# The stages behind the experts, written batch by batch

### Which function is being tuned?

```python
x = x + tanh(g_xattn[0]) * perceiver_attention(ctx, layernorm(x))   # 16 heads
x = x + tanh(g_ffn[0])   * moe(layernorm(x))                        # 64 experts, top 8, capacity 64, one shared
x = x + tanh(g_xattn[1]) * context_attention(layernorm(x), ctx)
x = x + tanh(g_ffn[1])   * mixed_ffn(layernorm(x))

def context_attention(hc, hq):
    Sim = (hc @ w1)[:, :, None] + (hq @ w2)[:, None, :] + einsum(hc * w3, hq) + b_sim
    A = softmax(Sim, axis=2);  hq_hat = A @ hq
    Batt = softmax(max(Sim, axis=2), axis=1);  hc_bar = sum_i Batt_i hc_i      # one row for each batch
    return concat([hc, hq_hat, hc * hq_hat, hc * hc_bar]) @ W_qv + b_qv

def mixed_ffn(x):
    g = mean_s(relu(x @ gate_w1.T + gate_b1) @ gate_w2.T + gate_b2)            # 8 numbers for each batch
    mW1 = W1 + g . TW1;  mb1 = b1 + g @ Tb1;  mW2 = W2 + g . TW2;  mb2 = b2 + g @ Tb2
    return gelu(x @ mW1.T + mb1) @ mW2.T + mb2
```

### Which lines change?

Everything behind the last expert group is written as functions of the batch, and the calls are interleaved with batch 0 ahead. GpSimd normalises the four tiles of batch 1. The row means of the context attention are products of TensorE in place of weighted sums on VectorE. The bias rows `b_qv` and `b2` are added as products with a row of ones. The token order of the expert stage becomes the plain one, so that each scatter bank holds one batch. GpSimd:

```diff
+            for n, ready in ((1, "hc_ready"), (2, "z_ready")):
+                pool.wait_ge(sem("rstd_ready"), n)
+                for t in range(TILES, T):
+                    pool.tensor_scalar(ya[:, t, :], xs[:, t, :], mv[:, t, 0:1], rstd[:, t:t + 1],
+                                       ALU.subtract, ALU.mult).then_inc(sem(ready), 1)
```

ScalarE (the bodies of the functions are the former loops' with one batch each):

```diff
-            act.wait_ge(sem("scattered"), PG * G)
-            act.activation(outT[:, 0:512], bank(0), ACT.Copy).then_inc(sem("outT_ready"), 1)
-            root(2)
...
-            root(3)
...
-            act.wait_ge(sem("mb1_ready"), 1)
+            for b in range(B):
+                act.wait_ge(sem("scattered"), PG * (G - 1) + b + 1)
+                act.activation(outT[:, N * b:N * (b + 1)], bank(b), ACT.Copy).then_inc(sem("outT_ready"), 1)
...
+            root_half(2, 0)
+            act.wait_ge(sem("hcT_full"), 1)
+            act.activation(hcT[:, 0:N], bank(0), ACT.Copy).then_inc(sem("hcT_ready"), 1)
+            root_half(2, 1)
+            weigh(0)
+            weigh_batch(0)
+            save_turned(0)
+            weigh(1)
+            save_attended(0)
+            weigh_batch(1)
+            save_turned(1)
+            root_half(3, 0)
+            save_attended(1)
+            save_normed(0)
+            rectify(0)
+            root_half(3, 1)
+            save_normed(1)
+            rectify(1)
+            act.activation(gelu_warm[:, :], eps_t[:, :], ACT.Gelu_apprx_tanh)
```

VectorE:

```diff
-            norm_stream(2, "hc_ready", add_experts)
...
-            vo.mark(dve.tensor_scalar(row[:, :], small_at("b_qv_row"), tg[:, 1:2], None, ALU.mult))
-            vo.settle()
-            vo.mark(dve.tensor_tensor(xs[:, :, :], xs[:, :, :], row[:, :].unsqueeze(1).broadcast_to([P, T, D]), ALU.add))
...
-            for t in range(TILES):
-                for b in range(B):
-                    k = TILES * b + t
-                    if t:
-                        dve.wait_ge(sem("hce_ready"), B * (t - 1) + b + 1)
-                        ins = dve.scalar_tensor_tensor(out=hce[:, b, :], in0=ya[:, k, :], scalar=e8[:, k:k + 1],
-                                                       in1=hce[:, b, :], op0=ALU.mult, op1=ALU.add)
-                    else:
-                        ins = dve.tensor_scalar(hce[:, b, :], ya[:, k, :], e8[:, k:k + 1], None, ALU.mult)
-                    ins.then_inc(sem("hce_ready"), 1)
...
-            norm_stream(3, "z_ready", add_context)
...
+            def normalise_zero(n, ready):
+                dve.wait_ge(sem("std"), 2 * n - 1)
+                dve.wait_ge(sem("var"), 2 * n - 1)
+                vo.mark(dve.reciprocal(rstd[:, 0:TILES], std[:, 0:TILES]))
+                vo.settle()
+                for t in range(TILES):
+                    dve.tensor_scalar(ya[:, t, :], xs[:, t, :], mv[:, t, 0:1], rstd[:, t:t + 1], ALU.subtract, ALU.mult)\
+                        .then_inc(sem(ready), 1)
+            def invert_second(n):
+                dve.wait_ge(sem("std"), 2 * n)
+                dve.wait_ge(sem("var"), 2 * n)
+                dve.reciprocal(rstd[:, TILES:T], std[:, TILES:T]).then_inc(sem("rstd_ready"), 1)
...
+            add_experts(0)
+            measure_batch(0)
+            add_experts(1)
+            normalise_zero(2, "hc_ready")
+            measure_batch(1)
+            invert_second(2)
+            score(0)
+            find_best(0)
+            dve.wait_ge(sem("hcT_full"), 2)
+            dve.tensor_copy(hcT[:, N:2 * N], bank(1)).then_inc(sem("hcT_ready"), 1)
+            save_best(0)
+            save_spread(0)
+            normalise_weights(0)
+            score(1)
+            find_best(1)
+            fold_mean(0)
+            save_best(1)
+            multiply(0)
+            save_spread(1)
+            normalise_weights(1)
+            add_context(0)
+            measure_batch(0, lambda: fold_mean(1))
+            multiply(1)
+            normalise_zero(3, "z_ready")
+            add_context(1)
+            measure_batch(1)
+            blend_gates(0)
+            invert_second(3)
+            mix_biases(0)
+            add_up(0)
+            blend_gates(1)
+            mix_biases(1)
+            add_down(0)
+            add_up(1)
```

TensorE:

```diff
-            for p in range(PG):
-                scatter(G - 1, p, last=(p == PG - 1))
...
-            keep_clock(12)
-            turn_tiles(0, "hc_ready", "hcT_full", fill=7)
...
-            keep_clock(10)
-            turn_tiles(2, "z_ready", "zT_full", fill=6)
...
+            keep_clock(6, 2)
+            for b in range(B):
+                for p in range(PG):
+                    if b and p == 2:
+                        turn_out(0)
...
+                    for part in (ehi, elo):
+                        ins = pe.matmul(bank(b), part[:, p, :], give[p][:, N * b:N * (b + 1)], start=False,
+                                        stop=(p == PG - 1 and part is elo))
+                ins.then_inc(sem("scattered"), 1)
...
+            def batch_mean(b):
+                pe.wait_ge(sem("e8_ready"), b + 1)
+                pe.wait_ge(sem("negm_ready"), b + 1)
+                pe.matmul(small_bank(b)[:, 0:1], ones_f[:, :], es[:, b:b + 1], start=True, stop=True)
+                for t in range(TILES):
+                    ins = pe.matmul(small_bank(b)[:, 1:2], ya[:, TILES * b + t, :], e8[:, TILES * b + t:TILES * b + t + 1],
+                                    start=(t == 0), stop=(t == TILES - 1))
+                ins.then_inc(sem("hcb_full"), 1)
...
+            keep_clock(2)
+            turn_out(1)
+            keep_clock(8)
+            turn_batch(0, 0, "hc_ready", "hcT_full")
+            keep_clock(3)
+            similarities(0)
+            feature_bias(0)
+            turn_batch(1, 1, "hc_ready", "hcT_full")
+            turn_best(0)
+            similarities(1)
+            spread_best(0)
+            feature_bias(1)
+            turn_weights(0)
+            batch_mean(0)
+            attend(0)
+            turn_best(1)
+            features(0, hcT, wc[:, 0, :], "wc_ready")
+            features(0, hqh, wqv[:, 1, :], "hqh_ready")
+            spread_best(1)
+            features(0, f3, wqv[:, 2, :], "f3_ready", last=True)
+            turn_weights(1)
+            batch_mean(1)
+            attend(1)
+            features(1, hcT, wc[:, 1, :], "wc_ready")
+            features(1, hqh, wqv[:, 1, :], "hqh_ready")
+            turn_batch(0, 2, "z_ready", "zT_full")
+            features(1, f3, wqv[:, 2, :], "f3_ready", last=True)
+            gate(0)
+            keep_clock(4, 6)
+            gate_sums(0)
+            gate_rows(0)
+            pe.wait_ge(sem("tw_loaded"), 16 * TWL)
+            pe.wait_ge(sem("blend_ready"), 1)
+            mix(tw1, 0, 0, "mw1_full")
+            turn_batch(1, 3, "z_ready", "zT_full")
+            mix(tw2, 0, 1, "mw2_full")
+            gate(1)
+            up(0)
+            gate_sums(1)
+            gate_rows(1)
+            pe.wait_ge(sem("blend_ready"), 2)
+            mix(tw1, 1, 0, "mw1_full")
+            out_bias(0)
+            out_bias(1)
+            pe.wait_ge(sem("mw2_ready"), 1)
+            mix(tw2, 1, 1, "mw2_full")
+            up(1)
+            for b in range(B):
+                down(b)
```

More of the change, by code:

```diff
@@ L264, in flamingo_block @@
         wc = sb("wc", [P, B, D])
-        row = sb("row", [P, D])
         hsum = sb("hsum", [P, B])
@@ L788, in _, with weigh, weigh_batch @@
             over_groups(group)
-            act.wait_ge(sem("scattered"), PG * G)
-            act.activation(outT[:, 0:512], bank(0), ACT.Copy).then_inc(sem("outT_ready"), 1)
-            root(2)
             for b in range(B):
[L795 to L800, removed]
+                act.wait_ge(sem("scattered"), PG * (G - 1) + b + 1)
+                act.activation(outT[:, N * b:N * (b + 1)], bank(b), ACT.Copy).then_inc(sem("outT_ready"), 1)
+            def weigh(b):
+                act.wait_ge(sem("nmx_ready"), b + 1)
+                for t in range(TILES * b, TILES * (b + 1)):
+                    act.activation(aw[:, t, :], simc[:, t, :], ACT.Exp, bias=nmx[:, t:t + 1], accum_out=asum[:, t:t + 1])\
+                        .then_inc(sem("aw_ready"), 1)
+            def weigh_batch(b):
+                act.wait_ge(sem("negm_ready"), b + 1)
+                act.activation(e8[:, TILES * b:TILES * (b + 1)], mi[:, TILES * b:TILES * (b + 1)], ACT.Exp,
+                               bias=negm[:, b:b + 1], accum_out=es[:, b:b + 1]).then_inc(sem("e8_ready"), 1)
             def save_turned(b):
@@ L804, in save_turned, with save_attended, save_normed, rectify @@
                 act.activation(aT[:, N * b:N * (b + 1)], bank(5 + b)[0:M, :], ACT.Copy).then_inc(sem("aT_ready"), 1)
-            save_turned(0)
-            act.wait_ge(sem("negm_ready"), 1)
-            for b in range(B):
[L809 to L812, removed]
+            def save_attended(b):
                 act.wait_ge(sem("hqh_full"), b + 1)
```

(226 more changed lines are left out.)

103 lines of the change are left out of this document (11 added, 92 removed).

### Where does the old version spend its time?

The page is one execution under the profiler, slowest core; times in us unless marked ns, Lnnn a source line. Parts: engine busy times, 40 slices in busy tenths (PEclk is TensorE's granted clock), DMA queues, the critical chain, the costliest instruction groups (busy, mean ns, idle before and its releaser), DMA issues.

```text
span 458.8 us, 6956 instructions
## 1 busy us (share of the span) xinstructions
PE 427.9 (93%) x2527; PEld 288.6 (63%) x2527; DVE 300.8 (66%) x556; ACT 282.7 (62%) x502; POOL 225.7 (49%) x167
## 2 busy tenths in 40 slices
PE   8869999999999999999999999997589989789897
PEld 6646655665775775675676574675357767678536
DVE  6774865766666676586576677877578665396631
ACT  3655867776686786786777764242558887344331
POOL 7416449657757856866776686204467530000000
PEclk8979999999999999999999999999799999899999
DMA  7600001001011001101000100067468997600001
GB/s 212 198 1 18 2 0 42 1 25 41 2 29 43 3 29 40 23 9 42 30 3 23 31 1 30 0 138 172 133 197 243 256 272 171 124 1 1 1 0 46
DMA packets 21381, 30.20 MB, mean 66 GB/s; under 512 B 7523, under 2 KB 13925, under 8 KB 21349
## 3 DMA queue, kind: packets, MB, share of 16 engines
q1 hardware_dynamic: 19813, 26.63, 22.3%
q0 software_dynamic: 1536, 3.15, 2.8%
HBM read 28.28 MB, written 1.43 MB: 65 GB/s over the span
## 4 chain that ended last, share of the span: by engine, by line
PE 75%; DVE 12%; ACT 4%; issue 3%; POOL 3%; DMA 2%; DVEq 0%; POOLq 0%
PE psum L1397 15%; PE psum L1359 8%; PE psum L1385 8%; PE psum L1386 8%; PE psum L1602 6%; PE psum L1340 4%; PE psum L1411 3%; PE psum L1423 3%; POOL xr L559 3%; PE psum L1659 2%; PE psum L1764 2%; PE psum L1287 2%; PE psum L1798 2%; PE psum L1785 2%; PE psum L1313 1%
## 5 line engine op out<-in xcount | busy, mean ns | idle before, releaser
L611 ACT ACTIVATE pt<-psum 128x512 f32<-128x512 f32 (+1 forms) x160 | 93.5, 596 | 71.7 <-PE psum L1386 69.7
L922 DVE TENSOR_REDUCE nmax<-psum 128x1 f32<-128x592 f32 x128 | 96.1, 772 | 33.0 <-PE psum L1359 32.8
L521 POOL TENSOR_TENSOR psm<-psm,pt 128x1024 f32<-128x1024 f32 (+1 forms) x47 | 111.9, 2380 | 7.9 <-ACT pt L611 2.5
L1397 PE MATMUL psum<-pt,vv 128*64 128x512 f32 (+1 forms) x320 | 75.2, 598 | 0.0
L1359 PE MATMUL psum<-kk,qq 128*128 128x296 f32 x256 | 61.6, 322 | 6.3 <-ACT qq L639 3.6
L1385 PE MATMUL psum<-qq,kk 128*128 128x512 f32 (+1 forms) x160 | 66.3, 415 | 0.3 <-issue 0.3
L517 POOL TENSOR_TENSOR psm<-pt 128x1024 f32<-128x1024 f32 x16 | 38.0, 2376 | 58.1 <-ACT pt L611 58.1
L1386 PE MATMUL psum<-qlm,ko 68*128 68x512 f32 (+1 forms) x160 | 64.4, 403 | 0.0
L1359 PEld LDWEIGHTS psum<-kk,qq 128*128 128x128 f32 x256 | 44.9, 193 | 29.3 <-issue 17.3
L559 POOL DMA_INDIRECT xr<-rows,tok x32 | 35.3, 1103 | 26.3 <-DVE tok L1073 18.4
L1397 PEld LDWEIGHTS psum<-pt,vv 128*64 128x64 f32 (+1 forms) x320 | 21.4, 136 | 41.2 <-issue 36.8
(11 more groups left out here) (256 smaller groups left out, 719.9 us busy)
## 6 DMA issues: line engine op xcount, KB each, us to landing
wgu<-in_wgu_dram SPq DMA_DIRECT2D x8, 768.0 KB, 8.6
tw<-in_tw_dram SPq DMA_DIRECT2D x16, 256.0 KB, 6.7
queue<-places SPq DMA_DIRECT2D x16, 256.0 KB, 5.3
rsum<-shares SPq DMA_DIRECT2D x26, 128.0 KB, 2.9
wdn<-in_wdn_dram SPq DMA_DIRECT2D x8, 384.0 KB, 6.9
wx<-in_wqkv_dram SPq DMA_DIRECT2D x8, 192.0 KB, 3.2
xs<-in_x_dram SPq DMA_DIRECT2D x2, 256.0 KB, 3.5
wo<-in_wout_dram SPq DMA_DIRECT2D x8, 64.0 KB, 2.6
```

The costliest lines, as they stand in the source:

```text
L521: pool.tensor_tensor(psm[b][0:w, :, :], psm[b][0:w, :, :], pt[b][0:w, jt, :, :], ALU.add)\
L611: act.activation(pt[u % 2][0:w, jt, h, :], sbank[h][0:w, :], ACT.Exp, scale=SCALE)\
L922: dve.tensor_reduce(nmax[:, c % 2, r // TILES, r % TILES:r % TILES + 1], xb(c, j).rearrange("p (a n) -> p a n", a=2)[:, :, 0:KH], AX.XY, A ...
L1397: ins = pe.matmul(obank[DH * h:DH * (h + 1), :], vv[b][0:w, jt, DH * h:DH * (h + 1)], pt[b][0:w, jt, h, :], start=(jt == 0), stop=(jt == J ...
```

### How long did it take before?

| | |
|---|---|
| time, median of 3 runs (range) | 466.36 us (462.02 to 467.91) |
| profiled execution: its own time | 460.76 us |
| profiled execution: span of the core | 458.8 us |
| TensorE busy / VectorE / ScalarE / GpSimd | 427.9 / 300.8 / 282.7 / 225.7 us |
| mean granted clock of TensorE | 0.978 of full |
| last scatter begins / ends | 393.82 / 399.37 us |
| first mixing product of the weights begins | 434.00 us |

### What happened to the run time?

New time over old: 1.0062, so slower.

The changed kernel takes 466.6 us, the kernel before 464.02 us in the same 20 rounds (medians). The ratio is 1.0062 with a 95% interval of [1.0036, 1.0089]: about 2.9 us slower, where 457.5 us was forecast. The profiled execution has a span of 462.8 us at a mean granted clock of 0.967 (before: 458.8 us, 0.978).

What follows compares the result with a forecast made beforehand. A chain through every engine, ending in 22 us of TensorE alone, was taken as the bound. 11.2 us off, about 2 and 0.5 us given back: net about 8.7 us of 466.4, so 457.5 us, with 451 to 463 holding 8 times in 10.

Steps and rivals of the forecast that it cites:

- 11.2 us taken off the way to the first mixing product: From the last scatter to the first mix: what batch 1 adds there comes off the path, 11.2 us in sum.
- 2.5 us given back: About 2 us for batch 1's pieces inside TensorE's saturated block and 0.5 us for batch 0 queueing behind batch 1.
- a drop of the clock: Idle TensorE in the middle stages halves the clock for half the 22 us block: 11 us, near 469; over 2% slower: 0.05.
- batch 1's part of the second norm: Ahead of the first mix: comes off the path, worth about as much as the third norm's 2.9 us; both 5.8 us.
- the bias row: On VectorE ahead of the first mix: its 1.2 us goes.
- half of the exponentials: On ScalarE ahead of the first mix: half of 2.86 us of exponentials goes, 1.4 us.
- the scatter's clock: Scatter's middle, at half clock after a 2 us gap: seven fillers now bridge the gap, 1.5 us gained.
- batch 1's part of the third norm: Ahead of the first mix: lies 2.9 us behind the first batch's part and comes off the path.
- the Gelu table: Ahead of the first mix: its 1.3 us leaves the path, as it is now loaded behind the first gate sums.
- batch 0 standing behind steps of batch 1 in a queue: On ScalarE and VectorE: batch 0 sometimes queues behind batch 1's pieces, 0.5 us given back.
- Given back in the final block: TensorE's saturated last 22 us: batch 1's gate product, transposes and sums now stand inside it, about 2 us.
- GpSimd's tiles: GpSimd's four normalisations: some 0.3 to 0.5 us each, from 1275 ns for 512 columns, staying beside the path.

### Why was the prediction wrong?

The forecast was 457.5 us, 8.7 us less, as the sum of 11.2 us taken off the way to the first mixing product and 2.5 us given back; the kernel came out 0.6% slower. (It started from 466.4 us, the median of three runs; the 20 rounds gave 464.0. Its own sum comes to 457.7.)

**The main cause is TensorE's clock, and the step that failed is the one that left it out of the sum.** The change dropped half of the products of ones behind the last expert group (46 to 23), which had bridged TensorE's waits. Between 406 and 410 us TensorE was busy 2.43 us of 4, and from about 409 us it ran at half clock for some 14 us. With 18 such products put back and nothing else changed, the clock stayed full and the ratio to the kernel before went from 1.0062 [1.0036, 1.0089] to 0.9931 [0.9892, 0.9971], some 6 us; batch 0's sum behind the context attention came 4.8 us earlier in the trace. The kernel before, with 13 of its own products taken away, also fell to half clock, at 412 us, and became slower, by 1.1% as a ratio and 0.7% by the medians. The prediction did name a drop of the clock as the way to a slower kernel, but gave it a chance of 0.05 and priced it in the final block of TensorE; it struck in the context attention, and the final block kept its full clock.

**The gain at full clock was sized too high: 6.4 us, not 11.2.** With the clock kept the way from the last scatter to the first mixing product is 33.8 us against 40.2. Up to batch 0's sum behind the context attention 3.9 us were won where 7.0 had been summed (batch 1's part of the second norm, the bias row, half of the exponentials, the scatter's clock), and from there on 2.5 where 4.2 had been (batch 1's part of the third norm, the Gelu table). The prediction took 0.5 us for batch 0 standing behind steps of batch 1 in a queue. The trace with the clock kept shows much longer waits of that kind:

```profile
406.68 0.16 DVE L1207 TENSOR_REDUCE mbest<-mi 128x1 f32<-128x4 f32 x1
409.52 0.27 PE L1762 MATMUL psum<-ident,mbest 128*1 128x128 f32 x1
410.33 0.27 DVE L1214 TENSOR_REDUCE m<-psum 1x1 f32<-1x128 f32 x1
411.92 0.38 PE L1766 MATMUL psum<-m,ones_f 1*128 1x1 f32 x2
...
422.64 0.69 DVE L1239 TENSOR_TENSOR f<-hcT,hqh 128x512 f32<-128x512 f32 x1 [0.85 <-ACT hqh L813]
423.25 0.17 DVE L1179 RECIPROCAL rstd<-std 128x4 f32<-128x4 f32 x1
```

VectorE has batch 0's best score at 406.84 us, but TensorE turns it 2.7 us later, since the transposes of batch 1, fed by GpSimd, come first in its list. That wait was 1.5 us in the changed kernel; the rest of it is due to the added products of ones themselves. The maximum is then reduced 0.5 us late, behind VectorE's copy for batch 1, and spread 1.3 us late, behind six products of ones and batch 1's scores. Earlier, batch 0's root waits 0.8 us on ScalarE for the copy of batch 1's expert sums and the table load behind it. Later, batch 0's root of the third norm is ready at 422.12 us, and its reciprocal starts 1.1 us later, behind the product `f` of batch 1; 0.6 us before that go to a piece of batch 1 placed between the statistics. Together these waits are 7.0 us, more than the missing 4.8, so they do not all count in full; they are read from the trace alone, and no run moved one of them.

**Given back in the final block: 4.4 us, not 2.** From the first mixing product to the last row of the result it grew from 22.09 to 26.50 us. The chain shows 1.7 us between the two mixes of batch 0 for batch 1's transposes, 1.05 us for batch 1's gate product, 0.9 us for its gate sums and the blend on VectorE, and 0.44 us for the bias rows (1.08 against 0.64); the last 0.3 us were not traced. The first of these is partly GpSimd's: with VectorE normalising, it was 0.59 us and the block 25.45.

**GpSimd's tiles were neither 0.3 to 0.5 us nor beside the path.** They took 0.79 us each, against 0.28 on VectorE. The estimate had scaled a GpSimd operation on 512 columns, which took 1.27 us, down to 128. Putting them back on VectorE gave a ratio of 0.996 [0.9915, 1.0004], but with the clock still at half for 10 us: GpSimd delayed TensorE, and the fall comes without it too. The Trainium skill's "GPSIMD Engine Reference" (section 4.1) calls operations with one input on GpSimd roughly line-rate. The trace of the changed kernel disagrees for this one, a subtraction and a product with two scalars for each row: it took 2.8 times as long as on VectorE, and the measurement decides.

**Right were** the scatter at full clock (its 16 products with batch 0's turning between them took 4.5 us against 5.55, 1.1 of the 1.5 us forecast, with six products of ones ahead of it and not seven), the earlier second norm of batch 0 (8.05 us after the scatter's start against 11.09), and the Gelu table's load, 1.28 us, which no longer stands on the way to the first mixing product. The kernel with both VectorE for the tiles and the 18 products has a ratio of 0.988 [0.9832, 0.9928] to the kernel before, 1.2% faster; the forecast for the change itself was 1.9%.

### What carries over to other kernels?

A product that nobody reads can be part of the timing: when steps are reordered, the waits of TensorE move, and each must be bridged again at its new place, before the reordering is judged. Writing two batches crosswise into in-order queues has a price at every step where the leading batch stands behind the other, so walk the lead batch through each queue and add up what stands ahead of it. Work moved into a block that TensorE fills alone costs its full length plus the waits it brings along: here 4.4 us where 2 had been counted. A profile shows one execution, so its clock should be set against that of the other executions before a stretch is priced from it.

### What did the runs show of the hardware?

A fall of the clock cost more than the idle time ahead of it: in the changed kernel 1.6 us of idle time between 406 and 410 us, in waits of at most 0.67 us, were followed by about 14 us at half clock, for which the windows from 410 us on show TensorE busy throughout. With 18 products of ones in these waits the same steps ended 4.8 us earlier.

Where it falls moves with small changes. With VectorE for the tiles and the 18 products the clock held through the old place and fell from 418 to 421 us, behind 10 us in which the trace shows TensorE busy without a gap; the same products in the kernel with GpSimd and the 18 products kept the full clock. In the kernel before with 13 products of ones fewer it fell a second time, in the first mixing products at about 440 us. In the other direction, the kernel before ran from 410 to 414 us with TensorE busy 2.84 us of 4 and kept its clock.

The executions of one kernel differ in the same way: in the 20 of the changed kernel the mean granted clock went from 0.956 to 0.974 and the time from 468.9 down to 462.5 us, the higher clocks with the shorter times.
